# Attention of a transformer layer on eight cores: score products and products with the high part of p as row tiles of 64 partitions

**Profile.** The page is one execution under the profiler, slowest core; times in us unless marked ns, Lnnn a source line. Parts: engine busy times, 40 slices in busy tenths (PEclk is TensorE's granted clock), DMA queues, the critical chain, the costliest instruction groups (busy, mean ns, idle before and its releaser), DMA issues.

```text
span 3584.5 us, 59978 instructions; the slowest of 8 cores (3566.6 to 3584.5 us)
## 1 busy us (share of the span) xinstructions
PE 3530.8 (99%) x22120; PEld 1526.5 (43%) x22120; DVE 2157.1 (60%) x2305; ACT 1854.6 (52%) x1928; POOL 158.6 (4%) x141
## 2 busy tenths in 40 slices
PE   7999999999999999999999999999999999999999
PEld 3344444444344444444444444444444444444444
DVE  6443344441899999999999999999996111000000
ACT  2221222221888888888888888888886222100000
POOL 1221221110000000000000000000000000000000
PEclk8999999999999999999999999999999999999999
DMA  8456455554310112102121021110211453621310
GB/s 231 111 189 191 132 171 170 171 165 124 107 37 11 51 37 49 48 2 60 37 49 49 2 49 49 33 42 24 50 37 37 153 188 102 204 74 62 106 36 30
DMA packets 133198, 310.87 MB, mean 87 GB/s; under 512 B 24472, under 2 KB 73624, under 8 KB 117808
## 3 DMA queue, kind: packets, MB, share of 16 engines
q1 hardware_dynamic: 128176, 290.22, 27.5%
q0 software_dynamic: 4736, 16.80, 1.7%
HBM read 201.43 MB, written 105.54 MB: 86 GB/s over the span
## 4 chain that ended last, share of the span: by engine, by line
PE 97%; DVE 1%; issue 1%; ACT 1%; DMA 0%; DVEq 0%; SPq 0%; ACTq 0%
PE ps_s L437 13%; PE ps_s L438 12%; PE ps_a L456 12%; PE ps_a L472 7%; PE ps_c L480 6%; PE ps_s L410 3%; PE ps_s L412 3%; PE ps_s L411 3%; PE ps_s L406 2%; PE ps_s L407 2%; PE ps_s L408 2%; PE ps_s L504 2%; PE ps_s L506 2%; PE ps_s L527 2%; PE ps_s L505 2%; PE ps_s L528 2%
## 5 line engine op out<-in xcount | busy, mean ns | idle before, releaser
L958 DVE TENSOR_TENSOR plo<-p,phi 128x1024 bf16<-128x1024 f32 x1024 | 1228.9, 1223 | 99.5 <-ACT p L665 29.9
L665 ACT ACTIVATE p<-ps_s,nsh 128x1024 f32<-128x1024 f32 x1024 | 1125.9, 1114 | 240.7 <-PE ps_s L438 214.4
L437 PE MATMUL ps_s<-qab,kst 128*128 128x512 bf16 x2048 | 781.4, 382 | 13.7 <-ACT p L665 13.7
L438 PE MATMUL ps_s<-qcd,kst 128*128 128x512 bf16 x2048 | 778.2, 380 | 0.0
L456 PE MATMUL ps_a<-phi,vh 128*128 128x512 bf16 x2048 | 610.7, 380 | 6.1 <-DVE phi L965 6.1
L965 DVE CAST phi<-p 128x1024 bf16<-128x1024 f32 x640 | 440.9, 689 | 39.2 <-ACT p L665 25.7
L661 ACT ACTIVATE phi<-ps_s,nsh 128x1024 bf16<-128x1024 f32 x384 | 427.5, 1113 | 35.6 <-PE ps_s L438 35.5
L437 PEld LDWEIGHTS ps_s<-qab,kst 128*128 128x128 bf16 x2048 | 198.8, 97 | 369.0 <-issue 166.8
L456 PEld LDWEIGHTS ps_a<-phi,vh 128*128 128x128 bf16 x2048 | 200.1, 98 | 250.7 <-issue 13.0
L438 PEld LDWEIGHTS ps_s<-qcd,kst 128*128 128x128 bf16 x2048 | 200.8, 98 | 190.1 <-issue 2.9
L472 PE MATMUL ps_a<-plo,vh 128*32 128x512 bf16 x4096 | 268.5, 382 | 0.0
(11 more groups left out here) (240 smaller groups left out, 4420.2 us busy)
## 6 DMA issues: line engine op xcount, KB each, us to landing
xn<-xN SPq DMA_DIRECT2D x32, 512.0 KB, 9.3
xt<-xT SPq DMA_DIRECT2D x16, 1024.0 KB, 13.2
V_s<-vt SPq DMA_DIRECT2D x16, 1024.0 KB, 5.0
vh<-V_s SPq DMA_DIRECT2D x16, 1024.0 KB, 12.7
wst<-wblk SPq DMA_DIRECT2D x24, 512.0 KB, 8.9
WH_s<-eoh SPq DMA_DIRECT2D x40, 256.0 KB, 2.5
WL_s<-eol SPq DMA_DIRECT2D x40, 256.0 KB, 3.4
KH_s<-ehi SPq DMA_DIRECT2D x64, 128.0 KB, 4.5
```

What stands on the lines that cost most here:

```text
L437: tensor.matmul(dst, kk, qab[h % 2][:, qb * 512:(qb + 1) * 512], start=True, stop=False)
L438: op = tensor.matmul(dst, kk, qcd[h % 2][:, qb * 512:(qb + 1) * 512], start=False, stop=True)
L665: scalar.activation(out=p32[i % XRING][:], in_=ps_s[i % 2][:], func=AF.Exp, scale=0.125, bias=shift).then_inc(s_p32, 1)
L958: vector.tensor_tensor(out=plo[i % PRING][:], in0=p32[i % XRING][:], in1=phi[i % PRING][:], op=ALU.subtract).then_inc(s_plo, 1)
```

**Timings so far.**

- time, median of 3: 3570.7 us (3570.42 to 3570.72)
- span of the profiled execution, slowest core: 3584.5 us (cores 3566.6 to 3584.5)
- granted TensorE clock, by core: 0.991 to 0.998 of full
- TensorE busy: 3530.8 us, 99%
- VectorE busy: 2157.1 us, 60%
- ScalarE busy: 1854.6 us, 52%
- TensorE's share of the chain that ended last: 97%

**Reference program.**

```python
xn = layernorm(x)
q, k, v = split(xn @ qkv_w.T)                    # 16 heads of 64
attn = softmax(einsum('bhqd,bhkd->bhqk', q, k) / 8)
att = einsum('bhqk,bhkd->bhqd', attn, v) @ proj_w.T
ffn = mean over the two experts of gelu(xn @ W1[e]) @ W2[e]
out = x + att + ffn
```

**Patch.** K, q: the high and the low parts lie in buffers of their own, with the first 2048 keys of the head in partitions 0 to 63 and the other 2048 in 64 to 127, and q in both halves. A step now covers 128 keys of each half, and its scores are three products of parts (low by low is left out), each as two row tiles of 64 partitions, the halves going to two PSUM banks. The high products are cut into row tiles too: partitions 0 to 63 add into accumulator a, 64 to 127 into b, except in the first step of a block, whose products use all 128 partitions and a alone. `plo` goes into b. Three banks serve in turn as a and b. ScalarE writes p in fp32 alone, into a ring of 8, and the high part is the upper half of each fp32 number, read in place with every second bf16 position (`pup`); `plo` is p times (1 - 0.00275) less that. Accumulator a is copied out by ScalarE, VectorE adds b, ScalarE copies the half to be folded, and VectorE adds it; VectorE copies out the sums. The normalisation of two heads and its splits are cut in halves.

```diff
+PSCALE = 1.0 - 0.00275
...
-        kst = [sb(f"kst{i}", 32 * i, [128, NTOK], BF) for i in range(2)]
-        qab = [sb(f"qab{i}", 8 + 32 * i, [128, NQ], BF) for i in range(2)]
-        qcd = [sb(f"qcd{i}", 12 + 32 * i, [128, NQ], BF) for i in range(2)]
+        kh = [sb(f"kh{i}", 32 * i, [128, NTOK // 2], BF) for i in range(2)]
+        kl = [sb(f"kl{i}", 4 + 32 * i, [128, NTOK // 2], BF) for i in range(2)]
+        qh = [sb(f"qh{i}", 8 + 32 * i, [128, NQ], BF) for i in range(2)]
+        ql = [sb(f"ql{i}", 12 + 32 * i, [128, NQ], BF) for i in range(2)]
         vh = [sb(f"vh{i}", 16 + 32 * i, [128, 32, 128], BF) for i in range(2)]
-        p32 = [sb(f"p32{i}", o, [128, 1024], F32) for i, o in enumerate((24, 28, 56, 196))]
-        ysb = [sb(f"ysb{i}", 60 + 2 * i, [128, 512], F32) for i in range(2)]
-        phi = [sb(f"phi{i}", 128 + 2 * i, [128, 1024], BF) for i in range(PRING)]
+        pat = (24, 28, 56, 196, 128, 132, 136, 140)
+        p32 = [sb(f"p32{i}", o, [128, 1024], F32) for i, o in enumerate(pat)]
+        pup = [b[:].bitcast(BF).rearrange("p (n two) -> p n two", two=2) for b in p32]
+        ysa = sb("ysa", 60, [128, 512], F32)
+        ysb = sb("ysb", 62, [128, 512], F32)
         plo = [sb(f"plo{i}", 144 + 2 * i, [128, 1024], BF) for i in range(PRING)]
...
+        acc = [ps_a[0][:], ps_a[1][:], ps_x[:]]
...
             def scores(i):
                 h, qb, kp = head_of(i), qb_of(i), kp_of(i)
                 if i % SPH == 0:
-                    tensor.wait_ge(s_hd[h % 2], 96 * (h // 2 + 1))
+                    tensor.wait_ge(s_hd[h % 2], 128 * (h // 2 + 1))
                 if i < 2:
                     tensor.wait_ge(s_lo, max(last_tile_on(2 * i), last_tile_on(2 * i + 1)) + 1)
                 else:
                     tensor.wait_ge(s_p32, i - 1)
-                for j in range(2):
-                    kc = 2 * kp + j
-                    dst = ps_s[i % 2][:, j * 512:(j + 1) * 512]
-                    kk = kst[h % 2][:, kc * 128:(kc + 1) * 128]
-                    tensor.matmul(dst, kk, qab[h % 2][:, qb * 512:(qb + 1) * 512], start=True, stop=False)
-                    op = tensor.matmul(dst, kk, qcd[h % 2][:, qb * 512:(qb + 1) * 512],
-                                       start=False, stop=True)
+                ks, qs = slice(kp * 128, (kp + 1) * 128), slice(qb * 512, (qb + 1) * 512)
+                for t, (k_, q_) in enumerate(((kh, qh), (kh, ql), (kl, qh))):
+                    for j in range(2):
+                        rows = slice(64 * j, 64 * j + 64)
+                        op = tensor.matmul(ps_s[i % 2][:, j * 512:(j + 1) * 512], k_[h % 2][rows, ks],
+                                           q_[h % 2][rows, qs], start=(t == 0), stop=(t == 2),
+                                           tile_position=(64 * j, 0))
                 op.then_inc(s_S, 1)
 
             def pv_hi(i):
                 h, kp, n = head_of(i), kp_of(i), i // NKP
-                if phi_by_act(i):
-                    tensor.wait_ge(s_phE, count(phi_by_act, i))
-                else:
-                    tensor.wait_ge(s_phC, count(cast_by_dve, i))
+                tensor.wait_ge(s_p32, i + 1)
                 if i % SPH == 0:
                     tensor.wait_ge(s_vd[h % 2], 16 * (h // 2 + 1))
+                a, b = acc[2 * n % 3], acc[(2 * n + 1) % 3]
                 if kp == 0:
-                    if n < 2:
-                        tensor.wait_ge(s_lo, last_tile_on(4 + n) + 1)
+                    if n == 0:
+                        tensor.wait_ge(s_lo, last_tile_on(4) + 1)
+                    elif n >= 2:
+                        tensor.wait_ge(s_ab, n - 1)
+                    for j in range(2):
+                        tensor.matmul(a, vh[h % 2][:, kp + 16 * j], pup[i % PRING][:, j * 512:(j + 1) * 512, 1],
+                                      start=(j == 0), stop=False)
+                    return
+                if kp == 1:
+                    if n == 0:
+                        tensor.wait_ge(s_lo, last_tile_on(5) + 1)
                     else:
-                        tensor.wait_ge(s_o, n - 1)
+                        tensor.wait_ge(s_ya, n)
                 for j in range(2):
-                    tensor.matmul(ps_a[n % 2][:], vh[h % 2][:, 2 * kp + j], phi[i % PRING][:, j * 512:(j + 1) * 512],
-                                  start=(kp == 0 and j == 0), stop=(kp == NKP - 1 and j == 1))
+                    for half, dst in enumerate((a, b)):
+                        rows = slice(64 * half, 64 * half + 64)
+                        op = tensor.matmul(dst, vh[h % 2][rows, kp + 16 * j],
+                                           pup[i % PRING][rows, j * 512:(j + 1) * 512, 1],
+                                           start=(kp == 1 and j == 0 and half == 1),
+                                           stop=(kp == NKP - 1 and j == 1),
+                                           tile_position=(64 * half, 0))
+                if kp == NKP - 1:
+                    op.then_inc(s_A, 1)
 
             def pv_lo(gr):
                 i0 = gr * G
                 h, n = head_of(i0), i0 // NKP
+                b = acc[(2 * n + 1) % 3]
                 tensor.wait_ge(s_plo, i0 + G)
                 if kp_of(i0) == 0:
                     if n == 0:
@@ -469,16 +474,17 @@
                     kp = kp_of(i)
                     for q in range(0, 128, 32):
                         j, e = divmod(q, 64)
-                        tensor.matmul(ps_a[n % 2][q:q + 32, :], vh[h % 2][:, 2 * kp + j, e:e + 32],
+                        tensor.matmul(b[q:q + 32, :], vh[h % 2][:, kp + 16 * j, e:e + 32],
                                       plo[i % PRING][:, j * 512:(j + 1) * 512],
-                                      start=False, stop=False, skip_group_check=True, tile_position=(0, q))
+                                      start=False, stop=False, skip_group_check=True,
+                                      tile_position=(0, q))
                 for i in range(i0, i0 + G):
                     kp = kp_of(i)
                     for j in range(2):
-                        for part, src in enumerate((phi, plo)):
+                        js = slice(j * 512, (j + 1) * 512)
+                        for part, src in enumerate((pup[i % PRING][:, js, 1], plo[i % PRING][:, js])):
                             q = 32 * (2 * j + part)
-                            op = tensor.matmul(ps_c[q:q + 32, :], ones32[:],
-                                               src[i % PRING][:, j * 512:(j + 1) * 512],
+                            op = tensor.matmul(ps_c[q:q + 32, :], ones32[:], src,
                                                start=(kp == 0), stop=(kp == NKP - 1),
                                                tile_position=(0, q))
                 op.then_inc(s_BC, 1)
...
             def exps(i):
                 h = head_of(i)
-                shift = nsh[:, h // 2:h // 2 + 1]
                 if i == 0:
                     scalar.wait_ge(s_nsh, 1)
                 scalar.wait_ge(s_S, i + 1)
-                if phi_by_act(i):
-                    if i >= PRING:
-                        scalar.wait_ge(s_BC, (i - PRING) // G + 1)
-                    scalar.activation(out=phi[i % PRING][:], in_=ps_s[i % 2][:], func=AF.Exp,
-                                      scale=0.125, bias=shift).then_inc(s_phE, 1)
-                if i >= XRING:
-                    scalar.wait_ge(s_plo, i - XRING + 1)
-                scalar.activation(out=p32[i % XRING][:], in_=ps_s[i % 2][:], func=AF.Exp,
-                                  scale=0.125, bias=shift).then_inc(s_p32, 1)
-
-            def evac_sums(n):
-                scalar.wait_ge(s_BC, (n + 1) * NKP // G)
-                if n >= 2:
-                    scalar.wait_ge(s_zp[n % 2], 16 * (n // 2))
-                scalar.activation(out=csb[n % 2][:], in_=ps_c[:], func=AF.Identity).then_inc(s_cs, 1)
-
-            def evac_half(n):
+                if i >= PRING:
+                    scalar.wait_ge(s_BC, (i - PRING) // G + 1)
+                scalar.activation(out=p32[i % PRING][:], in_=ps_s[i % 2][:], func=AF.Exp,
+                                  scale=0.125, bias=nsh[:, h // 2:h // 2 + 1]).then_inc(s_p32, 1)
+
+            def evac_a(n):
+                scalar.wait_ge(s_A, n + 1)
+                if n >= 1:
+                    scalar.wait_ge(s_o, n)
+                scalar.activation(out=ysa[:], in_=acc[2 * n % 3], func=AF.Identity).then_inc(s_ya, 1)
+
+            def fold_half(n):
                 h = n // NQB
                 mine, other = 64 * (h % 2), 64 - 64 * (h % 2)
-                if n >= 2:
-                    scalar.wait_ge(s_o, n - 1)
-                scalar.activation(out=ysb[n % 2][mine:mine + 64, :], in_=ps_a[n % 2][other:other + 64, :],
+                scalar.wait_ge(s_ab, n + 1)
+                scalar.activation(out=ysb[mine:mine + 64, :], in_=ysa[other:other + 64, :],
                                   func=AF.Identity).then_inc(s_ys, 1)
 
```

(139 more changed lines are left out.)

**Effect.** The kernel now needs 5.1% less time.

The changed kernel takes 3388.5 us where the kernel before takes 3570.7 us: the ratio is 0.9485, with a 95% interval of 0.9472 to 0.9498, so 182 us less. The forecast was 3385 us.

The account below looks back on a forecast made before the run. TensorE was taken to bound the attention stage. From 3571 us, 205 us came off for shorter periods and 19 us were added back for score-buffer waits, giving 3385 us, range 3345 to 3480 us.

Parts of the forecast that it names:

- TensorE's slots set the time: Attention loop: TensorE bounds; 32 slots per four steps become 28, 6.9 us becoming 6.03 us, before borders.
- Two row tiles run side by side: Score products: row tiles overlap as column tiles do, so a step has three score rounds instead of four.
- Borders between tile forms, 0.1 us each: Attention loop on TensorE: two borders per four steps take 0.23 us; the first shows 0.09 us.
- The period of four steps: Attention loop on TensorE: four steps fall from 7.13 us to 6.26 us, 28 slots plus 0.23 us.
- free or half pace: High-half reads at every second position: half pace would add 660 us, about 4030 us; chance of slower overall 0.14.
- The product with all 128 partitions in the first step of a block: One attention step in sixteen uses the whole array for its first products: two more borders, 0.2 us per 16 steps.
- The waits on the score buffers: Between column stretches a 1.08 us step is shorter than one exponential; short waits give back some 10 to 20 us.

**Why the prediction was right, and where its terms were off.**

A slot here is the 0.215 us from the start of one 512-column product, or of one round of tiles side by side, to the start of the next. A period is four steps of the attention loop, a step 256 keys; there are 256 periods. A border is the place where TensorE goes from one tile form (whole array, row tiles, column tiles) to another.

**TensorE's slots set the time: right.** The forecast was 3385 us, from 28 slots per period in place of 32, and 3388.5 us were measured, against 3570.7 us before. The main cause is the row tiles: with everything else of the change kept, but scores and high products (those of p's high part with v) back on 128 partitions, the kernel took 3584 us, 196 us more. Without VectorE's cast and ScalarE's second exponential, but with whole-array products, it was thus 13 us slower than the kernel before, although both engines' busy time had fallen (2157 to 1824 us, 1855 to 1511 us): the vanished long periods gave back some 18 us and the read of p's high part in place took 33 us. That the row tiles would have gained as much with the cast kept is not shown. In the kernel before VectorE was busy for 1.68 us per step, and a step now takes 1.62 us, so by this estimate it would have become the bound.

**Two row tiles run side by side: right.** The pairs start 0.00 to 0.02 us apart, and three score rounds take the place of four. The Trainium skill, TensorEngine Tiling (Array Packing), section Gotcha 1: PSUM Pressure, says that row tiles write to different PSUM banks and can't use the same one at the same time; the two accumulators and the two score banks here keep to that, and no run here had two row tiles in one bank.

**Borders between tile forms, 0.1 us each: right, and they decide about the form of the change.** The forecast kept two borders per four steps, since the high products are row tiles too. With row tiles for the scores alone, and the same number of slots, the kernel took 3553 us: each border over which the form changes lengthened a distance from 0.215 or 0.23 us to 0.31 or 0.32 us. So 165 of the 196 us hang on giving the high products the form of the scores, which by itself saves no slot. The Trainium skill, TensorEngine Tiling (Array Packing), section Key Properties, says that changing the tiling mode drains TensorE; the trace agrees as far as each such change lengthened the distance of starts by 0.09 to 0.10 us. What TensorE does in that time no run here shows.

**The period of four steps: mis-sized.** The forecast put it at 6.26 us and gave back 19 us for waits on the two score buffers, which comes to 6.33 us; 6.45 us were measured (6.55 us in every fourth), 0.12 us or 30 us in all more. The term that was too small is the read of p's high part in place. The forecast knew only two cases for it, free or half pace. It is neither: a round of 512 columns takes 0.23 us instead of 0.215 us. With whole-array products on both sides and the same 32 slots, the period is 7.27 us with it against 7.14 us without, 33 us in all. In the changed kernel, reading contiguous numbers instead shortened the period to 6.35 us, 26 us on the span; the rest is probably hidden in TensorE's waits for an exponential, 0.07 us per period there against 0.05 us. The Trainium skill, Advanced Engine Details and Errata, section Memory Cachelines, says that accesses to the same 16-byte line of SBUF run at full pace with at least two hits per line. Every second bf16 position hits a line four times, and by that rule the read would be free; the measurement differs, at about 7% for TensorE's moving operand, and decides.

**The product with all 128 partitions in the first step of a block: two borders forecast, one measured.** The forecast gave it 0.2 us per block of 16 steps. It stands right ahead of the column tiles, where a border is due in any case, so it adds one border: 6.55 us instead of 6.45 us, 0.10 us per block, 6 us in all less than forecast.

**The waits on the score buffers: right in kind, and in size.** Between two stretches of column tiles a step would take 1.10 us and an exponential takes 1.115 us. With exponentials of 1.01 us the period fell from 6.45 to 6.40 us and the time to 3374 us: 14 us, in the forecast's 10 to 20 us.

**A term that was missing: waits of the kernel before that vanish.** Once per two heads TensorE was held up by 2.64 us, 18.5 us in all: first 1.40 us for an exponential behind ScalarE's 2.00 us copy, then 0.96 us for a cast behind VectorE's 2.34 us pass over the same 2048 columns. The forecast read only typical periods, in which these don't show. After the change they are nearly gone, and not because the normalisation was halved: whole, the kernel took 3386 us. With exponentials once per step and the copy at the step where TensorE starts its column tiles, ScalarE has 2.2 us free there, and no cast is left for TensorE to wait for. How much of it is the new place, how much the lighter engines and how much the deeper ring of exponentials wasn't separated; in the kernel before, halves at the new places regained 8 us.

The books: the typical periods give (7.14 - 6.475) x 256 = 170 us, the vanished waits 18.5 us less 4 us that are left, 184.5 us in the stage, as measured on core 0 (1841.9 - 1657.4 us from the first to the last product for the sums). The forecast had 205 - 19 = 186 us. The gain from the periods was thus set 16 us too high: 30 us for the read in place, less 6 us for the border that isn't there, and less some 8 us by which the forecast's rounding and its 7.13 us for the average 7.14 us made the gain too small (4 x 7.13 - 4 x 6.26 - 0.2 = 3.28 us per block of 16 steps is 210 us, where it had 205 us). The vanished waits were left out. That 3385 us came so close to 3388.5 us is in part luck, as these two cancel.

**What to carry to other kernels.**

When TensorE alternates between tile forms, count the borders as well as the slots: a form that saves a slot in one product can lose it all at the borders, and giving the neighbouring product the same form, though it saves nothing there, is what pays. Read a stage by the distance between starts over a period, not by the busy share, and list the rare long periods too, as they hide what a full helper engine costs. Reading one operand in place instead of making a packed copy has a price on the engine that reads; here, with whole-array products, it cost 33 us and some 18 us came back. The time it saves on VectorE counts once TensorE's steps get shorter than VectorE's were.

**What the runs showed of the hardware that was not expected.**

- A bf16 moving operand read at every second position slows a round of 512 columns from 0.215 to 0.23 us, for whole-array products, row tiles of 64 and column tiles of 32 alike; in the records the product is modelled at 384 to 395 ns instead of 375 to 379 ns. The same sums in the kernel before, read from a packed copy, stand at 379 ns throughout.
- A border from row tiles to the whole array costs the same 0.1 us as one from or to column tiles (starts 0.31 to 0.32 us apart in the kernel with row tiles for the scores alone). The forecast had assumed as much; here it is measured.
